# Another order of projections, normalisation and values ahead of a causal attention

**Profile.** The page is one execution under the profiler, slowest core; times in us unless marked ns, Lnnn a source line. Parts: engine busy times, 40 slices in busy tenths (PEclk is TensorE's granted clock), DMA queues, the critical chain, the costliest instruction groups (busy, mean ns, idle before and its releaser), DMA issues. The chain is left out here.

```text
span 970.6 us, 11119 instructions
## 1 busy us (share of the span) xinstructions
PE 726.0 (75%) x3706; PEld 497.3 (51%) x3706; DVE 597.2 (62%) x1012; ACT 370.5 (38%) x753; POOL 346.0 (36%) x422
## 2 busy tenths in 40 slices
PE   1975688788889597869529478599768888666991
PEld 1764545344432576758427345355435454455880
DVE  4963545656740494734266776698886999763233
ACT  3321034334674232123215645766443555120330
POOL 2122123211111120526610044467654677125362
PEclk9988687679995797879859879899989999867996
DMA  4848124020000551156220000000023000103435
GB/s 166 277 60 116 22 36 67 2 34 2 1 1 1 236 195 34 67 175 183 105 78 0 1 0 1 0 1 1 1 96 164 0 1 1 34 16 117 132 121 173
DMA packets 37640, 65.98 MB, mean 68 GB/s; under 512 B 11618, under 2 KB 27618, under 8 KB 35954
## 3 DMA queue, kind: packets, MB, share of 16 engines
q1 hardware_dynamic: 33074, 52.89, 19.5%
q0 software_dynamic: 4512, 12.39, 3.5%
HBM read 39.65 MB, written 21.69 MB: 63 GB/s over the span
## 5 line engine op out<-in xcount | busy, mean ns | idle before, releaser
L1277 PE MATMUL PS<-FB,C 128*128 128x512 f32 x256 | 136.9, 635 | 5.3 <-DVE FB L1927 4.9
L1372 ACT ACTIVATE FA<-PS 128x512 f32<-128x512 f32 (+3 forms) x192 | 80.3, 497 | 71.5 <-PE PS L1048 70.9
L2053 POOL TENSOR_TENSOR FB<-FB,RBF 128x512 f32<-128x512 f32 x51 | 65.8, 1290 | 86.9 <-DVE FB L1918 86.9
L2004 POOL TENSOR_SCALAR_AFFINE_SELECT FA<-FA 128x128 f32<-128x128 f32 x128 | 36.1, 292 | 133.0 <-ACT FA L1372 131.0
L514 PE MATMUL PS<-C,FB 128*128 128x128 f32 x250 | 44.8, 303 | 50.5 <-DVE FB L1582 30.6
L2034 POOL DMA_INDIRECT GY<-FB x62 | 60.7, 979 | 53.1 <-DVE FB L1814 21.9
L1650 DVE TENSOR_REDUCE FA<-PS 128x2 f32<-128x1024 f32 (+2 forms) x64 | 67.4, 1086 | 12.0 <-PE PS L1027 11.7
L1048 PE MATMUL PS<-RA 64*128 64x512 f32 (+3 forms) x192 | 64.5, 490 | 7.8 <-ACT FA L1372 6.2
L514 PEld LDWEIGHTS PS<-C,FB 128*128 128x128 f32 x250 | 35.5, 157 | 61.7 <-DVE FB L1582 31.7
L1171 PE MATMUL PS<-WE,FB 128*128 x248 | 61.9, 394 | 0.0
L2044 POOL TENSOR_TENSOR FB<-WE,FB 128x512 f32<-128x512 f32 x32 | 43.5, 1359 | 48.3 <-ACT FB L1480 48.3
(11 more groups left out here) (264 smaller groups left out, 1625.7 us busy)
## 6 DMA issues: line engine op xcount, KB each, us to landing
WE<-in_wr SPq DMA_DIRECT2D x8, 1536.0 KB, 11.2
FB<-GX SPq DMA_DIRECT2D x14, 520.0 KB, 3.8
RA<-RA SPq DMA_DIRECT2D x48, 128.0 KB, 4.9
FB<-GY SPq DMA_DIRECT2D x8, 512.0 KB, 5.8
GX<-GX SPq DMA_DIRECT2D x1, 4030.0 KB, 27.5
GX<-FA SPq DMA_DIRECT2D x1, 3968.0 KB, 16.2
FA<-in_w SPq DMA_DIRECT2D x2, 1024.0 KB, 7.1
FA<-in_qkvo SPq DMA_DIRECT2D x1, 1536.0 KB, 20.1
```

The source lines that it names most:

```text
L1277: pe.matmul(bank(m), ident, shc[k % 4], start=n == 0, stop=n == DN - 1).then_inc(*yad.inc(ch, n, m))
L1372: act.activation(PT[n % 12][:, c0:], bank(4 + ring_no[(x, *a)] % 3)[:, c0:], ACT.Exp, scale=0.25).then_inc(*exd.inc(*a))
L2053: pool.tensor_tensor(shc[k % 4], sh[k % 5], Cs[(stc.no[ch, n] - 1) % 2], ALU.mult).then_inc(*cma.inc(ch, n, m))
```

**Old kernel.**

| | before |
|---|---|
| device time, median of 3 (lowest to highest) | 969.37 us (968.88 to 972.72) |
| profiled execution: its own time | 972.23 us |
| profiled execution: span of the trace | 970.6 us |
| mean granted TensorE clock | 0.848 |
| TensorE busy | 726.0 us (75%) |
| VectorE busy | 597.2 us (62%) |
| ScalarE busy | 370.5 us (38%) |
| GpSimd busy | 346.0 us (36%) |

**Reference program.**

```python
def proj(W, bias):
    y = jnp.einsum('bsd,ed->bse', x, W) + bias
    return y.reshape(b, s, NUM_HEADS, D_K).transpose(0, 2, 1, 3)
Q, K, V = (proj(Wq, bq), proj(Wk, bk), proj(Wv, bv))
Q = _apply_rope(Q, cos, sin)          # pairs of channels turned by the position's angle
K = _apply_rope(K, cos, sin)
scores = jnp.einsum('bhqd,bhkd->bhqk', Q, K) * (1.0 / math.sqrt(D_K))
scores = jnp.where(causal[None, None], scores, -jnp.inf)
probs = jax.nn.softmax(scores, axis=-1)
att = jnp.einsum('bhqk,bhkd->bhqd', probs, V)
...
x = L0_attn_x                          # 1 x 1024 x 256, 16 heads of 16 channels
x = x + 0.5 * _L0_ffn_ref(_layernorm(x), ...)
x = x + _L0_attn_ref(_layernorm(x), ...)      # the change is at the entry of this
x = x + 0.5 * _L0_ffn_ref(_layernorm(x), ...)
x = x + 0.5 * _L1_ffn_ref(_layernorm(x), ...) # mixture of 16 experts
x = x + _L1_attn_ref(_layernorm(x), ...)      # state space layer
x = x + 0.5 * _L1_ffn_ref(_layernorm(x), ...)
```

**Modification.** The helper that put the four projections of the first chunk in a pipeline goes. The list now has the projections and rotations of group pair 0 first (Q, then K), the split of Q, the statistics of the second chunk, the split of K, the projection of Q for pair 1, the scaling of the second chunk, the projection of K for pair 1, the transposes and splits of the second chunk, the values of both chunks, and the split of Q for pair 1. The split of K for pair 1 becomes a step of the stream of heads at the estimated time 3.

```diff
--- before.py
+++ after.py
@@ -137,21 +137,6 @@
         yield [("down", u, ch, 6), ("down", u, ch, 7), ("xadd", u, ch)]
 
 
-def project_steps(ch, what):
-
-
-    n = len(what)
-    for k in range(n + 2):
-        seg = []
-        if 2 <= k:
-            seg += [("rp2", ch, *what[k - 2])]
-        if 1 <= k <= n:
-            seg += [("rp1", ch, *what[k - 1])]
-        if k < n:
-            seg += [("pj", ch, *what[k])]
-        yield seg
-
-
 def values_steps(ch):
     for n in range(2):
         yield [("vj", ch, n), ("vadd", ch, n)]
@@ -237,11 +222,18 @@
     norm = list(norm_steps(1, 1))
     norm[-3:] = [[x for seg in norm[-3:] for x in seg]]
     yield [("xbo", 0), ("mfloor",), ("zeros",)]
-    yield from project_steps(0, [("q", 0), ("k", 0), ("q", 1), ("k", 1)])
-    yield from norm[:-1]
+    for part in (("pj", "rp1"), ("rp2",)):
+        for w in "qk":
+            yield [(x, 0, w, 0) for x in part]
+            if (part[0], w) == ("rp2", "q"):
+                yield from norm[:3]
+    yield [("pj", 0, "q", 1), ("rp1", 0, "q", 1)]
+    yield from norm[3:5]
+    yield [("pj", 0, "k", 1), ("rp1", 0, "k", 1)]
+    yield norm[-1] + [("xbo", 1)]
     yield from values_steps(0)
-    yield norm[-1] + [("xbo", 1)]
     yield from values_steps(1)
+    yield [("rp2", 0, "q", 1)]
 
     def turned(w, u, at):
         return [(at, [("pj", 1, w, u), ("rp1", 1, w, u)]), (at + 3, [("rp2", 1, w, u)])]
@@ -262,6 +254,8 @@
             done = max(done, ends[groups[k + 1]] + 4)
         heads += spread(segs, a, done)
         over[ch, g] = done
+    heads.append((3, [("rp2", 0, "k", 1)]))
+    heads.sort(key=lambda s: s[0])
     later = turned("k", 0, ends[0, 0]) + turned("k", 1, ends[0, 1])
     asks = [turned("q", u, over[0, 2 * u + 1] - 2) for u in range(2)]
     zeros = [[(over[0, g], [("mzero", 1, g)])] for g in range(4)]
```

**After the run.** Run time went down by 1.6%.

| | before | after |
|---|---|---|
| device time, median (lowest to highest), 4 runs each | 971.05 us (968.88 to 974.32) | 957.5 us (952.93 to 957.8) |
| profiled execution: its own time | 972.23 us | 957.8 us |
| profiled execution: span | 970.6 us | 956.2 us |
| mean granted TensorE clock | 0.848 | 0.853 |
| first projection's matmul starts | 67.53 us | 68.46 us |

The ratio of after to before is 0.9839, with a 95% interval from 0.9808 to 0.9869: 1.6% faster. Counted from the first projection, the first maxima come after 22.71 us instead of 40.87, which is 18.16 us sooner. On the clock of the span they come 17.23 us sooner, the first score of the heads 15.51, the last product with the values 14.9, and the end 14.4.

The account below looks back on a forecast made before the run. The prediction took VectorE's order to bound the entry, with the statistics behind all four splits. It summed 969.4 - 12.4 (earlier first maxima) + 1 (given back by two splits) = 958 us, 8 times in 10 between 952 and 965.

Parts of the forecast that it names:

- VectorE's order bounds the entry: Between feed-forward block and attention: the second chunk's statistics stand behind four splits, two needing a staging buffer that transfers still read.
- the first maxima would start at about 96 us: End of the entry, before attention: first maxima start at about 96 us instead of 108.40, 12.4 earlier.
- the statistics were put at 78.3 us: Second chunk's statistics, after Q's split: start at about 78.3 us, 2 us of it for K's rotation, instead of 93.49.
- from the statistics to the maxima 2.5 to 3.5 us were added to 14.91: Statistics to first maxima: K's split, two second-group rotations and the first chunk's V add 2.5 to 3.5 us to 14.91.
- K's first transfers wouldn't bind: Before the first maxima: the first K's transfers, about 93 us by the release at 92.22, don't bind.
- 21.01 us as the time that the 24 placing transfers need to issue: Transfers of the entry: all 24 need 21.01 us to issue, though the first group's maxima need only the first twelve.
- 1 us would come back: Near the first maxima: two splits, about 0.7 us each on VectorE, give about 1 us back.
- The way to a slower time: Into the attention: twelve late transfers delay the first maxima's transfer and the clock stays low; about 975 us; slower 0.05.

**Why the prediction came out at the measured time, and which terms were off.**

The main cause of the gain is that the second chunk's normalisation no longer stands on VectorE behind the third and fourth splits of Q and K. Before, VectorE waited 13.3 us for ScalarE's copies of the four splits, 9.15 of them for the third and fourth; after, it waited for none of them in the entry. With those two splits put off, and nothing else changed, the kernel took 0.9878 of the time before (0.983 to 0.9926) and the first maxima came 12.1 us sooner after the first projection; the whole change gave 0.9839 (0.9808 to 0.9869) and 18.2 us. The second part is the place of the statistics: moved up among the projections, with the splits left ahead of the second chunk's last parts, the kernel took 0.9889 (0.9846 to 0.9933) and the maxima came 8.6 us sooner. The two overlap, since either takes the statistics out from behind the splits. About 1.5 us of each of these three gains at the maxima is not the order but the clock of the projections, as told below.

The prediction said that VectorE's order bounds the entry, because the statistics stood behind four splits of which two need a staging buffer that transfers still read. That held. The staging wait is only a part of it: with staging buffers of their own for these two splits the statistics started at 88.34 us instead of 93.49, and at 81.70 with the splits gone from there; counted from the first projection that is 19.37, 25.96 and 13.87 us. What lies between 19.37 and 13.87 is the way of the two splits through GpSimd's sum and ScalarE's copy, for which VectorE stood 2.1 us each time, and its two subtractions of 0.69 us. The Trainium skill says in "PSUM — Partial Sum Buffer", section "Engine vs sequencer instructions", that the queues of ScalarE, VectorE and GpSimd are strict FIFO. The traces agree: the statistics needed nothing from the splits and started behind the last of them, at 93.49 us.

It said that the first maxima would start at about 96 us, 12.4 earlier. They started at 91.17, 17.23 earlier. This term was mis-sized, in two places.

First, the statistics were put at 78.3 us, 2 us later than the first split's transfers in the trace before, for K's rotation that now precedes them. That is 10.77 us after the first projection; it took 7.79. The rows of the kernel before:

```profile
72.15 1.41 DVE L1620 SCALAR_TENSOR_TENSOR FA<-PS,C,FA 128x512 f32<-128x512 f32 x2 [4.68 <-PE PS L510]
...
75.63 0.69 DVE L1626 TENSOR_TENSOR RA<-FA,RA 128x512 fp32r<-128x512 f32 x1 [2.07 <-ACT RA L1358]
```

and after:

```profile
71.53 1.41 DVE L1614 SCALAR_TENSOR_TENSOR FA<-PS,C,FA 128x512 f32<-128x512 f32 x2 [3.13 <-PE PS L504]
...
75.65 0.68 DVE L1620 TENSOR_TENSOR RA<-FA,RA 128x512 fp32r<-128x512 f32 x1
```

From the first rotation to the first low part it took 4.12 us instead of 3.48, so K's rotation cost 0.64 us and not 2: it ran where VectorE had waited 2.07 us for ScalarE's copy. Another 1.55 us is the clock: the first rotation started 3.07 us after the first projection instead of 4.62, as the four projections took 11.44 us instead of 13.23, at a granted clock of 1.00 (2.4 GHz all through) instead of 0.88. This is not the change's doing: the order of before took 11.66 and 11.68 us for the same 48 matmuls in the two kernels that changed only staging or only the splits, and 13.22 in the one with idle matmuls.

Second, from the statistics to the maxima 2.5 to 3.5 us were added to 14.91. It took 14.92. The rows of the kernel before:

```profile
97.18 1.38 DVE L1582 TENSOR_SCALAR FA<-X,FA 128x256 f32<-128x256 f32 x4 [1.47 <-POOL FA L1972]
...
99.28 1.97 PE L514 MATMUL PS<-C,FA 128*128 128x128 f32 x8 [7.39 <-DVE FA L1635]
...
101.70 1.29 DVE L1589 TENSOR_TENSOR XN<-PS,XN 128x512 fp32r<-128x512 f32 x2 [1.82 <-ACT XN L1338]
...
103.14 5.46 PE L510 MATMUL PS<-RA,XN 128*128 128x256 f32 x24 [1.89 <-DVE XN L1589]
```

and after:

```profile
82.12 1.21 PE L508 MATMUL PS<-C,FA 128*128 128x128 f32 x8 [2.23 <-DVE FA L1576]
...
83.99 7.33 PE L504 MATMUL PS<-RA,XN 128*128 128x256 f32 x48 [0.66 <-DVE FA L1614]
```

K's split and the two added rotations ran where VectorE had waited 1.47 us for GpSimd and 1.82 us for ScalarE: the transposes started 5.87 us after the statistics, against 5.79. The first chunk's values needed nothing of the second chunk, so TensorE started them 1.87 us after the transposes instead of 3.86, in the time in which it had waited for VectorE. That paid for the added matmuls: 48 took 7.33 us in one row, where before 24 of them took 5.46 us in a stretch granted 0.50, which is 1.2 GHz all through.

It said that K's first transfers wouldn't bind. They landed by 90.98 us, when ScalarE's next copy was released, 0.2 us before the maxima: no wait is seen there, but little room is left. It also read 21.01 us as the time that the 24 placing transfers need to issue. That row holds pauses in which the queue waited for the third and fourth split; with staging buffers of their own for these, twelve transfers were issued in 8.92 us and the other twelve in 7.66. The sum has no term from it.

It said that 1 us would come back, for two splits on VectorE near the maxima. 2.8 us came back between the two profiles (17.23 less 14.4), and hardly through the splits. From the first maxima to the next projection it is the same 7.25 us (108.40 to 115.65 before, 91.17 to 98.42 after), with both splits inside; the kernels with staging buffers of their own and with idle matmuls, which have no split there, took 7.04 and 7.03, so the splits cost about 0.2 us. The stretch behind it grew. The timeline before:

```profile
115.65 4.61 PE L510 MATMUL PS<-XN,RA 128*128 128x512 f32 x12 [0.18 <-DVE FA L1650]
...
124.29 0.60 PE L1031 MATMUL PS<-BC 128*128 128x512 bf16 x2 [1.10 <-DVE FA L1647]
...
125.32 0.45 PE L1048 MATMUL PS<-RA 64*128 64x512 f32 x2
```

and after:

```profile
98.42 5.49 PE L504 MATMUL PS<-XN,RA 128*128 128x512 f32 x12 [0.18 <-DVE FA L1644]
...
107.93 1.03 PE L1025 MATMUL PS<-BC 128*128 128x512 bf16 x2 [1.10 <-DVE FA L1641]
...
109.81 0.73 PE L1042 MATMUL PS<-RA 64*128 64x512 f32 x2
```

The same matmuls take longer: 5.49 us against 4.61, at a granted clock of 0.50 against 0.63, and 1.03 against 0.60, at 0.50 against 1.00. From this projection to the heads' first score it is 11.39 us against 9.67, and 1.31 of the 1.72 us are in these two rows. From there to the end another 1.1 us is lost, which the runs don't explain further.

This loss is not shown to be the change's. The twelve matmuls of the first row took 5.49 us in two kernels with the old order as well (staging buffers of their own, and idle matmuls), and 4.23 with the two splits put off alone. From the first maxima to the end the six profiled executions took 858.3 to 865.0 us. The lowest is the kernel with the splits put off alone and the highest the changed kernel, though both have the same order of steps from the maxima on. With the splits put off alone the profile gained 11.8 us at the maxima and 15.7 at the end, the whole change 17.2 and 14.4.

So two errors of opposite sign met, 4.8 us too little gain in the entry and 1.8 us too little given back. The forecast gain was 11.4 us; 14.4 lie between the two profiled spans and 13.55 between the medians. That 958 us was met within 1 us is luck in part: the sum started from a median of 969.37 us over the first three runs of the kernel before, which is 971.05 with the fourth, and what comes back behind the maxima differs from one execution to the next by more than the term for it.

The way to a slower time, in which the late transfers hold up the first maxima's own transfer and the clock stays low, didn't come about. The twelve late transfers were all issued by 100.94 us, and that of the first maxima at 105.18; no wait of TensorE for it shows ahead of the heads' first score. The clock in the gap before the maxima is worth little by itself: with idle matmuls in TensorE's gaps of the kernel before, the granted clock there rose from 0.70 to 1.00, the maxima came 2.0 us sooner after the first projection, and the time was 0.9971 of before (0.9933 to 1.0009).

**What to carry to other kernels.**

Where an engine idles although it has independent work behind, look in its waits for the instruction at the head of its order: a step that goes through two other engines and a buffer belongs behind work that needs none of them, if its result is needed only later. More buffers cure the wait for the buffer, not the way through the other engines; moving the step cures both. The granted clock of the matmuls behind a change can differ from one execution to the next, so a shift of 17 us at one point is not yet 17 us at the end: here 17.2 us became 14.4 in one kernel's profile, and 11.8 became 15.7 in another's.

**What the runs showed of the hardware.**

The granted clock over the same work differed between executions: the four projections took 11.66 and 11.68 us in the kernels with staging buffers of their own and with the splits put off, and 13.22 and 13.23 in the kernel with idle matmuls and the one before, which have them in the same order. Just before, TensorE had the same instructions of the feed-forward block in all four and then idled for 1.55 or 1.56 us; from 57 to 67 us it was granted 0.82 and 0.90 in the first two, 0.94 and 0.97 in the others. And raising the clock did not last: with the gaps filled by idle matmuls the stretch from 82 to 98.9 us was granted 1.00, and the one after it, ahead of which TensorE had idled 3.52 us with nothing in that gap, was granted 0.58. The Trainium skill says in "TensorE: Matmul & The Clock Gate", section "What's actually happening", that the throttled state is the default and activity releases it; both stretches agree with that, 1.00 with the gaps filled and 0.58 with the gaps back.
